# Attention steps without a hardware loop, and the query/key split moved into a score buffer and over three engines

**Profiler page.** The page is one execution under the profiler, slowest core; times in us unless marked ns, Lnnn a source line. Parts: engine busy times, 40 slices in busy tenths (PEclk is TensorE's granted clock), DMA queues, the critical chain, the costliest instruction groups (busy, mean ns, idle before and its releaser), DMA issues. The chain is left out here.

```text
span 2231.1 us, 50544 instructions
## 1 busy us (share of the span) xinstructions
PE 1661.4 (74%) x14050; PEld 1157.3 (52%) x14050; DVE 1568.6 (70%) x4981; ACT 987.5 (44%) x1807; POOL 880.4 (39%) x932
## 2 busy tenths in 40 slices
PE   2488887888888845999953777777777777808885
PEld 1255555555555625989851444444444444406664
DVE  4478877878788735666635888888888889625554
ACT  0265655655566521222211555555555555602332
POOL 0223534434354342444433334444444444313433
PEclk7699999999999977999985999899999999959999
DMA  4333333334333313222235454444544544343332
GB/s 137 52 60 71 73 73 71 69 65 75 69 73 76 70 39 79 67 67 69 64 119 102 88 104 102 107 101 99 115 95 95 118 96 108 65 150 92 105 101 63
DMA packets 267387, 191.98 MB, mean 86 GB/s; under 512 B 26095, under 2 KB 257297, under 8 KB 266468
## 3 DMA queue, kind: packets, MB, share of 16 engines
q1 hardware_dynamic: 251880, 155.28, 33.3%
q0 software_dynamic: 15360, 35.03, 5.1%
HBM read 95.21 MB, written 53.18 MB: 67 GB/s over the span
## 5 line engine op out<-in xcount | busy, mean ns | idle before, releaser
L889 DVE TENSOR_REDUCE mx<-A 128x2 f32<-128x512 f32 x1024 | 685.2, 681 | 201.1 <-PE A L1149 179.1
L743 ACT ACTIVATE probs<-B 128x1024 f32<-128x1024 f32 x512 | 523.5, 1023 | 392.2 <-PE B L1169 195.7
L1149 PE MATMUL A<-stack 126*128 126x256 bf16 x2048 | 397.9, 284 | 168.4 <-DVE mx L889 134.2
L1169 PE MATMUL B<-stack 128*128 128x256 bf16 x2048 | 365.7, 281 | 61.1 <-DMA stack<-mrow 60.1
L1149 PEld LDWEIGHTS A<-stack 126*128 126x128 bf16 x2048 | 164.3, 100 | 335.3 <-DVE mx L889 240.3
L1187 PE MATMUL M<-probs,vals 128*32 128x256 f32 x4096 | 296.1, 407 | 27.2 <-DVE On L912 24.0
L1169 PEld LDWEIGHTS B<-stack 128*128 128x128 bf16 x2048 | 199.4, 102 | 122.2 <-DMA stack<-mrow 35.4
L1583 PE MATMUL B<-xtT,w1s 128*128 128x256 f32 x896 | 219.0, 395 | 39.4 <-DVE xtT L1464 32.6
L644 POOL TENSOR_TENSOR h<-xn,back_rows 128x256 f32<-128x256 f32 x64 | 46.3, 724 | 506.1 <-DVE xn L844 506.1
L658 POOL DMA_INDIRECT gathered<-h,slot_in x192 | 187.0, 974 | 101.3 <-DVE slot_in L1035 52.6
L1592 PE MATMUL A<-w2s,hid 128*128 128x128 f32 x1792 | 219.9, 276 | 5.5 <-issue 5.3
(11 more groups left out here) (183 smaller groups left out, 2503.2 us busy)
## 6 DMA issues: line engine op xcount, KB each, us to landing
stack<-parts SPq DMA_DIRECT2D x768, 64.0 KB
xt<-gathered SPq DMA_DIRECT2D x112, 132.0 KB
probs<-gathered SPq DMA_DIRECT2D x40, 256.0 KB, 2.8
w<-in_w SPq DMA_DIRECT2D x4, 2048.0 KB, 9.9
back_rows<-mod_rows SPq DMA_DIRECT2D x64, 128.0 KB, 3.7
x_mid<-X SPq DMA_DIRECT2D x64, 128.0 KB, 1.9
hid<-expert_out SPq DMA_DIRECT2D x64, 128.0 KB
X<-in_x SPq DMA_DIRECT2D x32, 128.0 KB
```

Source lines behind the costliest of these rows:

```text
L743: act.activation(probs[c % 4][:, :, :, :], Bp[c % 2][:, :, :, :], ACT.Exp, scale=EXP_SCALE[l][c // 4]).then_inc(b_exp.handle, 1)
L889: dve.tensor_reduce(mx[u][:, h, :], A[h % 2][:, :, :], AX.X, ALU.max).then_inc(a_max.handle, 1)
L1149: ins = pe.matmul(A[h % 2][:, t, :], stack[u][0:n, h, 0, t * P:(t + 1) * P], stack[u][0:n, h, 1, :], start=True, stop=True)
L1169: ins = pe.matmul(Bp[c % 2][:, j, t, :], stack[u][:, h, 1, t * P:(t + 1) * P], stack[u][:, h, 0, :], start=True, stop=(l == 1))
```

**Starting point.**

- median of three runs: 2234.33 us (2229.03 to 2234.86)
- the profiled execution: 2232.88 us, span 2231.1 us, 50544 instructions
- TensorE matmul busy: 1661.4 us, 74%
- VectorE busy: 1568.6 us, 70%
- ScalarE busy: 987.5 us, 44%
- GpSimd busy: 880.4 us, 39%
- row maxima (L889), VectorE: x1024, 685.2 us busy, 681 ns each
- exponentials (L743), ScalarE: x512, 523.5 us busy, 1023 ns each
- GpSimd's first split operation (L620): x64, 66.4 us busy, 1038 ns each

**Task.**

```python
h = _layernorm(x, axis=-1) * (1 + ca) + sa
qkv = h @ W_qkv.T + b_qkv
qkv = qkv.reshape(B, S, 3, H, Hd).transpose(2, 0, 3, 1, 4)   # H = 16 heads, Hd = 8
q, k, v = (qkv[0], qkv[1], qkv[2])
scores = jnp.einsum('bhqd,bhkd->bhqk', q, k) / math.sqrt(Hd)
bias = -slopes[:, None, None] * rel
probs = jax.nn.softmax(scores + bias[None], axis=-1)
out = jnp.einsum('bhqk,bhkd->bhqd', probs, v)
x = x + ga * (out.transpose(0, 2, 1, 3).reshape(B, S, D) @ W_out.T + b_out)
h = _layernorm(x, axis=-1) * (1 + cb) + sb
x = x + gb * moe(h)
```

**Patch.** Three things are changed in attention. The hardware loop is gone, and all 40 steps are written out. The query and key products go to the first half of B0 instead of M0, so chunks 1, 2 and 3 of pass B all use B1 and chunk 4 in B0 waits until the products have been read. The split, four GpSimd operations after two on ScalarE, becomes: high part on ScalarE (from PSUM), remainder on VectorE (from PSUM), middle part on ScalarE, low part on GpSimd; the scale of the query is multiplied into its weights once at the start.

```diff
-LEAD, LAG, UNROLL, FIRST = 3, 5, 4, 6
...
-    for i in range(-LEAD, FIRST):
-        tick(peeled(i))
-    times = (B - FIRST - LEAD) // UNROLL
...
-    with eng.Fori(0, times) as k:
...
-        for i in range(FIRST, FIRST + UNROLL):
-            tick(lambda off, n=2: (k * UNROLL + (i + off), k * (UNROLL // n) + (i + off) // n, (i + off) % n))
...
-    for i in range(FIRST + UNROLL * times, B + LAG):
-        tick(peeled(i))
+LEAD, LAG = 3, 5
+BUFFER = (0, 1, 1, 1, 0, 1, 0, 1)
+HOLD = 4
...
+    for i in range(-LEAD, B + LAG):
+        tick(lambda off, n=2: (i + off, (i + off) // n, (i + off) % n) if 0 <= i + off < B else None)
...
-            def split_qk(b, k, u):
-
-                pool.wait_ge(qk_f32.handle, qk_f32.after(b))
...
-                ch.link(pool.tensor_tensor(p[:, :, 0, :], qk[:, :, :], one, ALU.mult))
-                ch.link(pool.tensor_tensor(rem[:, :, :], qk[:, :, :], p[:, :, 0, :], ALU.subtract))
-                ch.link(pool.tensor_tensor(p[:, :, 1, :], rem[:, :, :], one, ALU.mult))
-                pool.tensor_tensor(p[:, :, 2, :], rem[:, :, :], p[:, :, 1, :], ALU.subtract).then_inc(split.handle, 1)
+            def low_part(b, k, u):
+                pool.wait_ge(qk_mid.handle, qk_mid.after(b))
+                pool.tensor_tensor(parts[u][:, :, 2, :], rem[:, :, :], parts[u][:, :, 1, :], ALU.subtract)\
+                    .then_inc(split.handle, 1)
...
-            def read_qk(b, k, u):
+            def high_part(b, k, u):
                 act.wait_ge(qk_proj.handle, qk_proj.after(b))
-                act.wait_ge(split.handle, split.after(b - 1))
-                m = M0[:, :].rearrange("p (j s) -> p j s", j=2)
+                for half in range(2):
+                    act.wait_ge(stack_in[u][half], stack_in.of(k - 1))
+                src, dst = Bp[0][:, 0, :, :], parts[u][:, :, 0, :]
                 if l:
-                    ch.mark(act.activation(qk[:, 0, :], m[:, 0, :], ACT.Identity, scale=q_scale[:, 1:2]))
-                    ins = act.activation(qk[:, 1, :], m[:, 1, :], ACT.Copy)
+                    ins = act.activation(dst, src, ACT.Copy)
                 else:
...
+                    ch.mark(act.activation(dst[:, 0, :], src[:, 0, :], ACT.Identity, bias=qs_bias[:, 0:1]))
+                    ins = act.activation(dst[:, 1, :], src[:, 1, :], ACT.Identity, bias=qk_bias[:, 1:2])
+                ins.then_inc(qk_high.handle, 1)
+
+            def mid_part(b, k, u):
+                act.wait_ge(qk_rem.handle, qk_rem.after(b))
+                act.activation(parts[u][:, :, 1, :], rem[:, :, :], ACT.Copy).then_inc(qk_mid.handle, 1)
...
+            def remainder(b, k, u):
+                dve.wait_ge(qk_high.handle, qk_high.after(b))
+                dve.wait_ge(split.handle, split.after(b - 1))
+                src, high = Bp[0][:, 0, :, :], parts[u][:, :, 0, :]
+                if l:
+                    ins = dve.tensor_tensor(rem[:, :, :], src, high, ALU.subtract)
+                else:
+                    ch.mark(dve.scalar_tensor_tensor(out=rem[:, 0, :], in0=src[:, 0, :], scalar=qs_bias[:, 0:1],
+                                                     in1=high[:, 0, :], op0=ALU.add, op1=ALU.subtract))
+                    ins = dve.scalar_tensor_tensor(out=rem[:, 1, :], in0=src[:, 1, :], scalar=qk_bias[:, 1:2],
+                                                   in1=high[:, 1, :], op0=ALU.add, op1=ALU.subtract)
+                ins.then_inc(qk_rem.handle, 1)
...
             def project_qk(b, k, u):
+
                 pe.wait_ge(h_ready.handle, h_ready.after(b))
-                pe.matmul(M0[:, 0:S], wq[:, l, :], hT[u][:, :], start=True, stop=True)
-                pe.matmul(M0[:, S:2 * S], wk[:, l, :], hT[u][:, :], start=True, stop=True).then_inc(qk_proj.handle, 1)
+                pe.wait_ge(qk_rem.handle, qk_rem.after(b - 1))
+                pe.wait_ge(b_exp.handle, b_exp.after(b - 2, 1))
+                pe.matmul(Bp[0][:, 0, 0, :], wq[:, l, :], hT[u][:, :], start=True, stop=True)
+                pe.matmul(Bp[0][:, 0, 1, :], wk[:, l, :], hT[u][:, :], start=True, stop=True).then_inc(qk_proj.handle, 1)
...
-                pe.wait_ge(b_exp.handle, b_exp.after(b, c - 1) if c >= 2 else b_exp.after(b - 1, HH + c - 1))
+                if c == HOLD:
+                    if hold is None:
+                        pe.wait_ge(b_exp.handle, b_exp.after(b, 1))
+                    else:
+                        pe.wait_ge(qk_rem.handle, qk_rem.after(hold))
+                else:
+                    last = [d for d in range(c) if BUFFER[d] == BUFFER[c]]
+                    pe.wait_ge(b_exp.handle, b_exp.after(b, last[-1] + 1) if last else b_exp.after(b - 1, HH + c - 1))
...
                 if at(-3):
-                    m0_read((qk_f32, 1))
                     gate(*at(-3))
                 chunk(2)
                 a_pass(6)
                 if at(-1):
-                    m0_read((logits_read, -3), (qk_f32, 1))
+                    m0_read((logits_read, -3), (h_ready, 1), (mT_read, -1, 1))
                     turn_max(*at(-1), 1)
```

More of the change, by code:

```diff
@@ L47 @@
 EPS_IN = 1e-6
-DVE_MARKS = (96, 134)
 MIDST = (2, 4, 5, 7, 8, 10, 11, 13, 14)
@@ L157, in build @@
         ident_b = sb("ident_b", [P, P], BF16)
+        scale_row = sb("scale_row", [P, 2, P])
         slope_ident = sb("slope_ident", [P, HH, P], BF16)
@@ L198, in build @@
         hT = [sb(f"hT{u}", [P, S]) for u in range(2)]
-        qk = sb("qk", [P, 2, S])
+        qk = sb("qk", [P, 2, D])
         rem = sb("rem", [P, 2, S])
@@ L267, in build @@
         loads = [
-            (ident[:, :], a["ident"]), (ident_b[:, :], a["ident_b"].bitcast(BF16)), (slope_ident[:, :, :], a["slope_ident"].bitcast(BF16)),
+            (ident[:, :], a["ident"]), (ident_b[:, :], a["ident_b"].bitcast(BF16)),
+            (scale_row[:, :, :], a["scale_row"]), (slope_ident[:, :, :], a["slope_ident"].bitcast(BF16)),
             (dist[:, :], a["dist"].bitcast(BF16)), (before_tri[:, :], a["before_tri"].bitcast(BF16)), (ones_b[:, :], a["ones_b"].bitcast(BF16)),
@@ L344, in _ @@
                 ch.mark(dve.tensor_copy(run[:, :], region_row[:, :]))
+                ch.mark(dve.tensor_tensor(wq[:, :, :], wq[:, :, :], scale_row[:, :, :], ALU.mult))
                 ch.mark(dve.tensor_tensor(qs_bias[:, :], qk_bias[:, 0:1], q_scale[:, 0:1], ALU.mult))
@@ L382, in build, with run_ticks @@
                 experts(nc, layer, locals())
-LEAD, LAG, UNROLL, FIRST = 3, 5, 4, 6
-def run_ticks(eng, tick, ch=None, per=0):
-    def peeled(i):
-        return lambda off, n=2: (i + off, (i + off) // n, (i + off) % n) if 0 <= i + off < B else None
-    for i in range(-LEAD, FIRST):
-        tick(peeled(i))
-    times = (B - FIRST - LEAD) // UNROLL
-    if ch:
-        ch.before()
-    with eng.Fori(0, times) as k:
-        if ch:
-            ch.loop(k, per)
-        for i in range(FIRST, FIRST + UNROLL):
-            tick(lambda off, n=2: (k * UNROLL + (i + off), k * (UNROLL // n) + (i + off) // n, (i + off) % n))
[L405 to L408, removed]
-    for i in range(FIRST + UNROLL * times, B + LAG):
-        tick(peeled(i))
+LEAD, LAG = 3, 5
+BUFFER = (0, 1, 1, 1, 0, 1, 0, 1)
+HOLD = 4
+def run_ticks(tick):
+    for i in range(-LEAD, B + LAG):
+        tick(lambda off, n=2: (i + off, (i + off) // n, (i + off) % n) if 0 <= i + off < B else None)
 def held(at, off):
@@ L423, in attention @@
 def attention(nc, l, g):
-    (X, XR, X1, st, mv, rs, xn, hT, qk, rem, parts, stack, vals, mx, mneg, mrow, probs, heads, rsum, On, OnT, yT,
+    (X, XR, X1, st, mv, rs, xn, hT, rem, parts, stack, vals, mx, mneg, mrow, probs, heads, rsum, On, OnT, yT,
      st2, mv2, rs2, xn2, front_rows, back_rows, xb, qs_bias, h2, h3, h2T, eps_col, lg, rt, r1, sel, slot_in, token_ids, run) = (g[n] for n in (
-        "X XR X1 st mv rs xn hT qk rem parts stack vals mx mneg mrow probs heads rsum On OnT yT "
+        "X XR X1 st mv rs xn hT rem parts stack vals mx mneg mrow probs heads rsum On OnT yT "
         "st2 mv2 rs2 xn2 front_rows back_rows xb qs_bias h2 h3 h2T eps_col lg rt r1 sel slot_in token_ids run").split())
@@ L471, in attention @@
     y_view = expert_out[0][0:2 * B * S, :].rearrange("(c b t p) d -> c b p t d", c=2, b=B, p=P)
-    stats, xn_ready, qk_f32, x1_ready, stats2, xn2_ready, logits_read, slots_ready, pos_read = signals(
-        "stats", "xn_ready", "qk_f32", "x1_ready", "stats2", "xn2_ready", "logits_read", "slots_ready", "pos_read")
+    stats, xn_ready, x1_ready, stats2, xn2_ready, logits_read, slots_ready, pos_read = signals(
+        "stats", "xn_ready", "x1_ready", "stats2", "xn2_ready", "logits_read", "slots_ready", "pos_read")
     sel_ready, w_den = signals("sel_ready", "w_den")
@@ L483, in attention @@
                                         signal("pv", 4), signal("o_T", 2))
-    split, h2_ready = signals("split", "h2_ready")
+    h2_ready, = signals("h2_ready")
+    qk_high, qk_rem, qk_mid, split = signals("qk_high", "qk_rem", "qk_mid", "split")
     if l == 1:
@@ L601, in _ @@
```

(55 more changed lines are left out.)

**Outcome.** Run time went down by 3.3%.

The changed kernel took 2160.14 us (median of 4 runs, 2158.87 to 2161.18), against 2234.6 us for the kernel before (median of 4): 0.9668 of the time, 95% interval 0.9646 to 0.969, or 74 us less (69 to 79).

The account below looks back on a forecast made before the run. Neither VectorE nor TensorE was taken as full; time was lost where one held the other up in attention. 2234 - 46 (loop) + 26 (split) - 20 (M0) = 2194 us, 2150 to 2236 in 8 cases of 10.

Parts of the forecast that it names:

- the three terms: Parts of the predicted sum in attention: loop written out -46 us, split's new VectorE work +26 us, shared buffer M0 -20 us.
- The loop, forecast at 46 us: Attention's 20 looped batches per layer, written out at the written-out steps' rate: 27 us gained in layer 0, 19 in layer 1.
- VectorE's new work, forecast to cost 26 us: Split's remainder moved to VectorE: 0.8 us a batch, 52 us over 64 batches, half of it landing.
- GpSimd wasn't the bound: In the split, GpSimd gives up three of four operations, but it was not what limited the kernel.
- The M0 wait, forecast to give 20 us: TensorE's wait for ScalarE to read query and key from M0 goes; perhaps a third counts, 20 us over 64 batches.
- The 1.0 us a batch: Size given to TensorE's M0 wait: 11.8 + 6.8 us in 18 batches.
- the prediction's own way to lose: All 52 us of VectorE work land, one-buffer chunks cost 32 us, the M0 wait only moves: 2272 us; slower 0.07.
- three chunks in a row in one buffer would fit: Chunks 1 to 3 share one buffer without overlapping the exponential; some 2.3 us between chunks should mostly cover it.

**Why the prediction was right in its direction, and where it was wrong.**

The prediction was a gain of 40 us, to 2194 us with a range of 2150 to 2236 us, and the kernel went 74 us down to 2160 us. It lay in the range, near its lower end: one of the three terms had the wrong sign or was nothing, one came out near its size though its wait only moved, and the loop was larger than forecast.

**The main cause of the gain is the removed jump back of the hardware loop.** With the loop alone written out the kernel took 0.9759 of the time before, 54 us less, and with the loop put back into the changed kernel 56 us of the 74 were gone. Of this, most is the jump itself: the 8 rounds entered by a jump back took 6.4 us longer than the same steps written out in layer 0 and 5.8 us in layer 1, 49 us in all. The two rounds entered without one, which work their values out from the loop's register just the same, took 1.5 and 1.2 us longer; if every round paid that, 38 us would be left for the jumps alone. At a jump VectorE stood still for about 3 us (2.7 to 3.7 us between its branch and its next instruction, all 8 times), TensorE and ScalarE ran dry behind it, and TensorE's granted clock fell to a mean of 0.67 over the 4 us behind one of them. One round of 20 steps in place of five of four gave the whole gain as well (0.9748), but that kernel executed only 30 instructions more than the written-out one, so both the jumps and the work on the register were gone from it.
The Trainium skill, "Runtime: NRT & Kernel Launch", section "Instruction fetch mechanics", says that a taken branch to a target outside the small window of loaded instructions forces a fetch before the engine can go on. The pause behind the branch that is put down to no wait, and its absence where the branch wasn't taken (0.05 us), agree with it; no run here looks at the fetch itself.

**The loop, forecast at 46 us: right in mechanism, 8 to 10 us too small.** The forecast scaled the rates at which looped and written-out steps pass row maxima, but took every instruction on the row-maximum tile for a row maximum. There are 1024 maxima and 256 others on it, 20 a batch and not 16. With 400 in place of 320, the same windows give (400 x 350/303 - 400 x 150/140) + (400 x 450/380 - 400 x 100/89) = 34 + 24 = 58 us, against 54 to 56 measured.

**VectorE's new work, forecast to cost 26 us: the step that failed.** It was taken as 52 us of work of which half lands. The work was 52 us, and rather more than half of such work lands: with VectorE's remainder made twice the kernel lost 36 us for 52. But the forecast left out what GpSimd's three operations had cost VectorE. They had held up some of its operations on SBUF: layer 1's addition h<-On,xb, with both inputs in SBUF, took a mean of 1252 ns in the kernel before, and 426 ns once they were gone. With the loop and the buffer as in the changed kernel and only the split put back on GpSimd, the kernel took 0.9696 of the time before against 0.9668: the split as a whole cost nothing that can be measured (a gain of 6 us, with 8 us of uncertainty). VectorE's busy time rose by 16.4 us from the one to the other, so 36 of the 52 us came back. "GpSimd wasn't the bound" was true, and beside the point. That sharing is the cause is also shown by the reverse: three more GpSimd operations a batch, whose results nothing needed, lengthened VectorE's unchanged work by 73.5 us and the kernel by 44 us.
The Trainium skill, "SBUF — State Buffer", section "Who interferes with whom", describes a port pair that VectorE and GpSimd share as a lock held for a whole instruction, and names VectorE operations with two inputs in SBUF among those that want it, and row reductions among those that never do. The trace agrees: with the three operations more, such an addition took 1133 against 451 ns, and the row maxima 675 ns in either case.
One thing stays open. At 0.7 us per us, these 16.4 us more of VectorE's time should have cost 11 us, where 6 us were gained. That is 17 us apart, about twice the uncertainty of the measured 6 us. A shorter way from product to stack could make it up, and was not isolated.

**The M0 wait, forecast to give 20 us: measured 14 us (with 9 us of uncertainty), but not for the reason given.** The 1.0 us a batch was too much to begin with: 11.8 us on weight loads and 6.8 us on matmuls are one stop seen on both, so it was 0.66 us a batch. TensorE's wait for ScalarE to read query and key out of M0, 11.8 us in 18 batches of layer 0, did go, but a wait of 11.7 us in 19 batches on VectorE's copy of the gate's logits from M0 took its place, and that layer gained only 3.0 us from the buffer. Here the prediction's own way to lose, that the wait only moves, came true. Layer 1 gained 12.6 us, although there the wait even grew, from 10.0 us in 21 batches to 17.9 us in 22. A likely reason is that the new wait stands behind the scores of head 6 where the old one stood ahead of them, so that VectorE gets its next maximum sooner; this is argued, not shown. VectorE's waits for scores did shrink as the products moved to B0, from 46.4 to 39.3 us over 500 us of layer 1, but by as much in layer 0 (47.7 to 40.3 us over 400 us), which gained little. So it is luck that the term came out near its forecast size. The forecast that three chunks in a row in one buffer would fit held: TensorE's waits for an exponential before a chunk's scores, 11.2 us over 400 us of layer 0 in the kernel before, are not among the waits of the changed kernel, nor among those of the kernel with the loop alone written out.

So the sum of 46 - 26 + 20 = 40 should have been about 55 + 6 + 14 = 75.

**What to carry to other kernels.**

Where several engines run in lockstep, a loop's jump can be paid by the whole pipeline: look for idle time put down to nothing at a fixed period, count how often it comes, and have fewer jumps before making steps cheaper; here one round of twenty steps, which leaves neither a jump nor work on the loop's register, did as well as no loop (rounds of a length between were not tried). Price work moved off GpSimd by what it does to VectorE: compare an operation's shortest and mean duration, and where the mean is far above, look in the timeline for the GpSimd operation beside it. Where a run is meant to keep something and drop something else, count its instructions to see that it did. And count instructions on a tile by what they are before a rate is scaled.

**What the runs showed of the hardware.**

- A jump back of the loop left VectorE without an instruction for 2.7 to 3.7 us, and made the round behind it about 6 us longer than written out, 1.2 to 1.5 us of which a round without a jump also had. The other engines took 0.06 to 0.29 us for theirs, TensorE with 917 instructions traced in a round among them, where VectorE had 400 (layer 0).
- GpSimd operations on 128x512 elements held up VectorE's additions with both inputs in SBUF (426 ns alone, a median of 1364 ns beside one) and even an operation of 16 elements a partition (224 to 425 ns on average). Row maxima, which read TensorE's buffer, kept their times, and so did the statistics that VectorE takes of h in SBUF (in layer 1 of the kernel before, 279 ns alone and 276 beside one).
- After the change one such group is left: in layer 1, the norm of X takes 784 ns on average where the same operation on the two other tiles takes 339 and 343 ns. With 60 of them seen, up to 27 us of VectorE's time still goes there; 56 of its 64 executions overlap GpSimd's multiplication of the gates (L617).
